# ScalarE's order in an attention kernel: each group's transposed-weight copy moves behind the next group's logarithm and exponentials

### What is the reference?

```python
h = layernorm(x) * (1 + ca) + sa
q = relu(einsum('btd,nde->btne', h, enc_q)); v = relu(einsum('btd,nde->btne', h, enc_v))
m = metric(q)                                  # per head and channel
dist = sqrt((((q[:, idx] - q[:, :, None]) ** 2) * m).sum(-1) + 1e-8)   # window of 64
top, loc = top_k(-dist, 32)
infl = exp(top); infl = infl / (infl.sum(-1) + 1e-8)
context = einsum('btk,btkd->btd', infl, v[top_idx])
context = context + (norm(q) > 0.2) * 0.1 * (q / norm(q)) @ (hebb_U @ hebb_V)
x = x + ga * (q * context) @ decoder
h = layernorm(x) * (1 + cb) + sb
x = x + gb * (real(ifft(fft(h) @ w)) + bias)
```

### Which lines change?

In each of the four stages of ScalarE's body the call `weights_t` moves from ahead of `ln_distance` to behind `decay`. Every instruction, its operands and its waits stay as they are, and so do the other engines' streams.

```diff
-                weights_t(n - 1, 3, i - 1)
                 ln_distance(n, 0)
                 residual_t(i - 2)
                 distance(n, 0)
                 decay(n, 0)
+                weights_t(n - 1, 3, i - 1)
...
-                weights_t(n, 0, i)
                 ln_distance(n + 1, 1)
                 rstd(i - 2)
                 distance(n + 1, 1)
                 decay(n + 1, 1)
+                weights_t(n, 0, i)
 
                 left_out(n + 1, 1)
                 normed_ff(i - 2)
...
-                weights_t(n + 1, 1, i)
                 ln_distance(n + 2, 2)
                 values(i)
                 distance(n + 2, 2)
                 decay(n + 2, 2)
+                weights_t(n + 1, 1, i)
 
                 left_out(n + 2, 2)
                 result(i - 2)
...
-                weights_t(n + 2, 2, i)
                 ln_distance(n + 3, 3)
                 query_norm(i)
                 distance(n + 3, 3)
                 decay(n + 3, 3)
+                weights_t(n + 2, 2, i)
```

### What did one profiled run look like?

How to read it: one execution, slowest core, us unless ns; L and a number is a source line. 1 busy time by engine, 2 the same in 40 slices (tenths; PEclk the granted TensorE clock), 3 DMA queues, 4 the chain that set the end, 5 groups by cost and what they waited for, 6 DMA issues and landing times.

```text
span 412.5 us, 14549 instructions
## 1 busy us (share of the span) xinstructions
PE 307.4 (75%) x4798; PEld 210.6 (51%) x4798; DVE 361.6 (88%) x3193; ACT 271.5 (66%) x761; POOL 261.1 (63%) x354
## 2 busy tenths in 40 slices
PE   2894977696968777786868697777868686968565
PEld 1472545464645545454635565554546364645443
DVE  5699969979998989989898989899898989898811
ACT  2764667877776757677676667576767766775733
POOL 3376488776667676665666666765666666667420
PEclk9987789899998989898999989898989999898979
DMA  8100000000000000000000000000000000000000
GB/s 291 67 2 2 1 4 1 2 3 16 2 14 2 15 3 15 3 2 14 2 16 2 14 5 15 2 15 2 2 15 3 15 2 15 2 15 4 14 2 25
DMA packets 4395, 6.71 MB, mean 16 GB/s; under 512 B 480, under 2 KB 2784, under 8 KB 4320
## 3 DMA queue, kind: packets, MB, share of 16 engines
q1 hardware_dynamic: 3456, 4.20, 3.0%
q10 hardware_dynamic: 864, 1.59, 1.0%
HBM read 3.68 MB, written 2.10 MB: 14 GB/s over the span
## 4 chain that ended last, share of the span: by engine, by line
PE 44%; ACT 22%; issue 18%; POOL 9%; DVE 6%; DMA 1%; POOLq 0%
PE bank L1124 10%; POOL W L413 8%; PE bank L1140 8%; PE bank L1145 7%; ACT WT L647 5%; PE bank L1185 4%; PE bank L1116 3%; ACT Y L641 3%; ACT V L657 3%; ACT Y L628 2%; ACT Y L622 2%; PE bank L1080 2%; PE bank L1087 2%; PE bank L1154 2%; PE bank L1156 2%
## 5 line engine op out<-in xcount | busy, mean ns | idle before, releaser
L923 DVE MATCH_REPLACE8 R<-top,R 128x67 f32<-128x67 f32 x768 | 154.7, 214 | 0.0
L413 POOL TENSOR_TENSOR W<-Y,U 128x268 f32<-128x268 f32 x64 | 48.2, 754 | 112.7 <-ACT Y L641 101.3
L920 DVE MAX8 top<-R 128x8 f32<-128x67 f32 x768 | 117.2, 215 | 0.0
L1124 PE MATMUL bank<-CO,W 128*128 128x128 f32 x256 | 43.9, 296 | 73.9 <-POOL W L413 71.7
L647 ACT ACTIVATE WT<-bank 128x512 f32<-128x512 f32 x64 | 38.2, 597 | 54.1 <-PE bank L1124 53.9
L1124 PEld LDWEIGHTS bank<-CO,W 128*128 128x128 f32 x256 | 28.0, 145 | 85.1 <-POOL W L413 77.3
L395 POOL TENSOR_TENSOR A<-Q,HM 128x512 f32<-128x512 f32 x63 | 67.8, 1075 | 1.9 <-DVE MH L850 1.9
L923 DVE MATCH_VALUE_LOAD R<-top,R 128x8 f32 x768 | 61.2, 80 | 0.0
L920 DVE MAX8 first<-S 128x8 f32<-128x67 f32 x256 | 39.2, 216 | 20.5 <-ACT S L572 20.4
L923 DVE MATCH_REPLACE8 R<-first,S 128x67 f32<-128x67 f32 x256 | 51.6, 214 | 0.0
L1087 PEld LDWEIGHTS bank<-Q,A 128*32 128x32 f32 x2048 | 38.2, 112 | 22.0 <-POOL A L395 12.5
(11 more groups left out here) (149 smaller groups left out, 581.6 us busy)
## 6 DMA issues: line engine op xcount, KB each, us to landing
X<-x SPq DMA_DIRECT2D x8, 256.0 KB, 6.6
out<-OUT SPq DMA_DIRECT2D x16, 128.0 KB, 1.7
WE<-weights ACTq DMA_DIRECT2D x1, 369.5 KB, 5.9
WE<-weights ACTq DMA_DIRECT2D x1, 320.0 KB, 8.0
CO<-consts ACTq DMA_DIRECT2D x1, 320.0 KB, 8.8
CO<-consts ACTq DMA_DIRECT2D x1, 281.5 KB, 6.8
WE<-weights ACTq DMA_DIRECT2D x1, 193.0 KB, 4.0
CO<-consts ACTq DMA_DIRECT2D x1, 64.0 KB, 4.4
```

The source lines that it names most:

```text
L413: g.tensor_tensor(frame, Y[:, u % 2], U[:, u % 2], ALU.mult).then_inc(weights_ready, 1)
L920: v.max(found[:, k], src[:, u % 2, k]).then_inc(top8_found, 1)
L923: v.match_replace(R[:, u % 2, k], found[:, k], src[:, u % 2, k], TAKEN).then_inc(marked if r < ROUNDS - 1 else group_taken, 1)
L1124: last = t.transpose(pW[u % 2][:, k], W[:, u * GB + k], ident)
```

### How long did it take before?

| | |
|---|---|
| time, median of 3 runs | 416.86 us (416.65 to 417.96) |
| the profiled execution | 414.25 us, its span 412.5 us |
| VectorE busy | 361.6 us (88%) |
| TensorE matmuls busy | 307.4 us (75%), mean granted clock 0.924 |
| ScalarE busy | 271.5 us (66%) |
| GpSimd busy | 261.1 us (63%) |
| copies to WT (L647) | 64 of 597 ns, 38.2 us |

### What happened to the run time?

New time over old: 1.041, so slower.

The changed kernel takes 433.5 us (median of 4 runs, 433.07 to 434.92) where the kernel before takes 416.75 us (median of 4, 415.19 to 417.96): a ratio of 1.041, 95% interval 1.0367 to 1.0453, 16.75 us by the medians. The forecast was 445 us, range 436 to 450. The direction and the place were right, the size was not.

A forecast was written before the change was run, and what follows sets the result against it. The prediction took a loop through ScalarE, GpSimd and TensorE as the bound. 14 to 15 supers times 1.96 us made 27 to 29 us (20 us with 1.4 us); it took 28 us: 445 us, range 436 to 450.

The forecast's parts named there:

- the loss goes through the context: TensorE's context matmuls start once the fourth group's copy is done; context, next scores and VectorE's wait follow 1.96 us later.
- VectorE's wait, since it exists, lets nothing be absorbed: VectorE already waits for scores behind the context in 14 of 16 supers, 20.4 us together, so nothing absorbs the delay.
- The size of the term: Fourth group's copy moves from 215.11 to about 217.07: 1.96 us in 14 to 15 supers, 27 to 29 us.
- the 0.6 us carries on: Second group's copy delays left_out and weights by 0.6 us, which takes away the logarithm's gain in third and fourth groups.
- the two orders sum to the same in the first group: First group: the copy ahead of the logarithm or behind the exponentials gives the same total, no loss or gain.
- the number of supers: The 1.96 us counts in 14 to 15 supers; the last, with no following group, loses little.
- The copy was priced by its duration: The moved copy on ScalarE was taken as 0.60 us, delaying left_out by 0.6 us in the second group.
- The second group was right in kind: Its copy ran in idle time before the value copies, which TensorE releases; behind the exponentials it delays weights by 0.6 us.
- The other side: First groups: the second exponential alone releases weights, 0.6 us earlier in 16 supers, 10 us in all, 407 us; faster 0.04.

### Why was the prediction right in direction and wrong in size?

The main cause: the context matmuls of a super start when ScalarE has copied the fourth group's transposed weights, and this copy now waits in ScalarE's queue behind a logarithm, a residual copy and two exponentials. The matmuls' idle time ahead of them went from 0.69 to 2.02 us in nearly every super. With this one copy moved alone the kernel took 433.9 us, as long as with all four (433.5 us); with it alone put back it took 417.4 us, against 415.7 us of the kernel before beside both.

- **That the loss goes through the context was right.** The forecast said that context, next scores and VectorE's wait follow the copy. They do: VectorE's wait for scores grew from 20.4 to 40.9 us. The Trainium skill, "Perfetto Trace Analysis", section "Tensor Engine Instruction (MATMUL, LD_WEIGHTS)", says that "ACT/DVE/GPSIMD are strict FIFO"; this trace agrees: the copy started at 224.62 us, behind the four instructions ahead of it in the program, although its transposes had started at 222.58 us and take 0.66 us.
- **VectorE, the busiest engine, is not what carries it.** The forecast called the loop one of ScalarE, GpSimd and TensorE, but argued that VectorE's wait, since it exists, lets nothing be absorbed. With the scores made and copied ahead of the context, and the copy of weights still late, the kernel took 417.0 us. VectorE waited 19.8 us instead of 40.9 us, yet a super still took 22.66 us where VectorE's four groups take about 21 us (5.2 us from group to group when it need not wait). In one super of the kernel before, VectorE was done at 215.75 us with the group that ScalarE's left_out takes up at 217.07 us; that is the closest of the four groups, and even there VectorE's result was 1.3 us early. By the timelines the pace is set by ScalarE's own order: it stands still until the context is there (3.4 us per super after the change, 1.85 us before) and only then goes on to the logarithms and the next weights. This reading rests on the timelines and the one run; no run took that standstill itself away.
- **The size of the term failed: 1.96 us per super in 14 to 15 supers was forecast, 1.39 us in 13 supers was measured.** The forecast let the fourth copy move to where left_out had stood (217.07 instead of 215.11 us), with the logarithm starting where it did. By its own account that is 0.6 us of lateness carried in from the second group and about 1.4 us of the copy's own. The own part was right: the copy starts 2.85 us after the start of its weights (221.77 to 224.62) where it started 1.50 us after (213.61 to 215.11), 1.35 us later. Three steps made the term too large. The first was that the 0.6 us carries on and takes the logarithm's gain in the third and fourth group away. The second group's copy did cost, 0.52 us, but the third gave 0.11 us back: with no copy ahead of it the logarithm started 1.39 us after the weights (217.07 to 218.46) instead of 1.99 us (208.80 to 210.79). So the fourth group's weights were 0.41 us late and not 0.6 us. From the value copies to the context the super became 1.74 us longer (0.52 - 0.11 + 1.33).
- **The second step was that the two orders sum to the same in the first group.** There the copy had made ScalarE wait for TensorE's transposes (0.16 us idle in the super before the change) while the distance that the logarithm needs was long there. Behind the exponentials the copy waits for nothing, and the logarithm starts 0.30 us after the scores' copy (231.53 to 231.83) instead of 1.05 us (221.96 to 223.01), while the copy behind it holds the queue for 0.5 us: 0.26 us were gained from the scores' copy to the next value copies. With 0.08 us more from context to scores that makes 1.56 us for this super (1.74 + 0.08 - 0.26); the median supers, 22.40 and 23.86 us, differ by 1.46 us.
- **The third was the number of supers and of long ones.** 4 of the 13 supers before were 0.3 to 0.5 us longer than the median one, and 2 of 13 after by some 0.3 us. The mean difference is therefore 1.39 us, 18.1 us in 13 supers; what makes the long ones long stays open (the granted clock in the four was 0.94, 0.88, 0.89 and 0.98, against 0.93 to 0.98 in the others). The stretch to the first context added 0.53 us, the next super 0.59 us, and the last gave 0.34 us back. Together 18.8 us, beside 18.9 us by the spans.
- **The copy was priced by its duration.** Its row says 0.58 us, but the next instruction started 0.48 us after it (224.62 to 225.10 us). The Trainium skill, "Perfetto Trace Analysis", under the timeline of a DVE or Act instruction, says that the reported end includes the acknowledgement of the write, while the next instruction may begin its prefetch when execution is done. The two numbers agree with that.
- **The second group was right in kind.** The forecast said that its copy had run in idle time ahead of the value copies, which TensorE releases. It had run for free, but in another wait: that of the logarithm for GpSimd's distance, which ended at 205.61 us. With it alone moved that wait stays, 1.40 us idle, and the kernel took 423.4 us against 415.7 us. This loss and the first and third group's gains nearly cancel: all three together cost 1.7 us.
- **The other side, 407 us through earlier exponentials in the first groups, was not how the change came out, but part of it exists.** With the first and third group's copies alone moved the kernel took 407.6 us against 415.75 us. The gain comes from a logarithm that no longer waits for transposes, and from the copy's own wait for them falling away. It does not come from weights that the exponential alone releases: in both kernels 61 of the 64 multiplications start 0.12 to 0.15 us after the end of left_out. The profiles account for about 5 us of these 8; this kernel's runs also had a higher granted clock (0.929 to 0.945 against 0.920 to 0.929).

### What carries over to other kernels?

Before moving an instruction in an in-order queue, look at two things for each place by itself: who waits for its result, and what the queue would do in the slot that it leaves. The same move cost 1.3 us per super where another engine stood ready for the result. It cost 0.5 us where the logarithm had to wait for GpSimd anyway, so that the copy ahead of it had been free. It gained 0.1 to 0.3 us where the copy, itself waiting for TensorE, had held back a logarithm that was ready sooner and nobody was waiting for the copy. For the price of an instruction take the distance to the next start in a packed stretch, not its duration, and sum a whole period of the loop, starts to starts, so that no lateness is counted in one stage and dropped in the next.

### What was not expected of the hardware?

ScalarE's instructions overlap in the records by about 0.1 us: the copy of 128x512 from PSUM lasts 0.58 to 0.60 us and holds the queue for 0.48 to 0.50 us where the next instruction is ready (224.62 to 225.10, 215.93 to 216.43 us), and the exponential of 128x268, which lasts 0.43 us, is followed after 0.33 us by a copy that does not use its result (224.29 to 224.62 us), but after 0.45 us where the next exponential reads its result (223.84 to 224.29 us). In these rows the chain of dependent instructions left no room for the overlap, and the independent copy put behind it cost less than its row says.
